# Softmax denominators of the second attention on quarters of the array

### Which function is being tuned?

```python
q = _split_heads(query @ q_w.T + q_b, h) / scale
k = _split_heads(query @ k_w.T + k_b, h)
v = _split_heads(query @ v_w.T + v_b, h)
scores = jnp.einsum('bhqd,bhkd->bhqk', q, k)
attn = jax.nn.softmax(scores.astype(jnp.float32), axis=-1).astype(query.dtype)
ctx = jnp.einsum('bhqk,bhkd->bhqd', attn, v)
```

### Which lines change?

The denominators are made on quarters of the array: 32 columns of ones for each of four matmuls, each over 256 of the 1024 columns of pbuf, so that a quarter of psB's 256 columns holds the sums of one head's 256 queries on 32 partitions. They are issued for two steps at a time, behind the product of the second one, with a counter of their own (t_on) that frees the pbuf, of which there are now five. At the end of a block VectorE copies only the products (128x512), takes the reciprocals straight from psB in two parts of 128x128, and SyncE's queue spreads them with eight transfers inside the core's memory to the 64 partitions of each head; eight steps later VectorE multiplies. The core of the diff:

```diff
-NP1 = 4
+NP1 = 5
...
+def l1_ones_at():
+    at = [[] for _ in range(64 + LAG1 + 1)]
+    for i in range(0, 64, 2):
+        at[i + 3 + (1 if i % 16 == 0 else 0)] += [i, i + 1]
+    return at
+
+def l1_norms_at():
+    at, todo, pv_at = [], [], l1_pv_at()
+    for n in range(64 * 8 + 16):
+        j, i = divmod(n, 64)
+        ended = []
+        if j and i <= LAG1:
+            ended += [4 * (j - 1) + x // 16 for x in pv_at[64 + i] if x % 16 == 15]
+        if j < 8:
+            ended += [4 * j + x // 16 for x in pv_at[i] if x % 16 == 15]
+        parts = []
+        for g in ended:
+            parts.append((g, 0))
+            todo += [(g, 1), (g, 2)] + [None] * 8 + [(g, 3), (g, 4)]
+        if todo and not ended:
+            x = todo.pop(0)
+            parts += [x] if x else []
+        at.append(parts)
+    return at
...
+    def spread(g):
+        e.wait_ge(k.s["v_rc"], 2 * g + 2)
+        if g:
+            e.wait_ge(k.s["v_nr"], g)
+        for q in range(4):
+            for half in range(2):
+                row = 64 * (q // 2) + 32 * half
+                e.dma_start(out=k.rB[row:row + 32, (q % 2) * 256:(q % 2 + 1) * 256],
+                            in_=k.rden[32 * q:32 * q + 32, :]).then_inc(k.s["d_rb"], 16)
+
+    piece(0)
+    piece(1)
+    for n, parts in enumerate(l1_norms_at()):
+        for g, part in parts:
+            if part == 2:
+                spread(g)
+        i = l1_piece_at(n)
+        if i is not None and i + 2 < 128:
+            piece(i + 2)
...
         for hh in range(2):
-            e.matmul(k.psB[hh * 64:(hh + 1) * 64, 0:512],
-                     l1_value(k, kc, j * 128 + hh * 64, 64),
-                     p[:, hh * 512:(hh + 1) * 512], start=(kc == 0), stop=(kc == 15))
-        for hh in range(2):
-            mm = e.matmul(k.psB[hh * 64:(hh + 1) * 64, 512:1024], k.ones64[:],
+            mm = e.matmul(k.psB[hh * 64:(hh + 1) * 64, 0:512],
+                          l1_value(k, kc, j * 128 + hh * 64, 64),
                           p[:, hh * 512:(hh + 1) * 512], start=(kc == 0), stop=(kc == 15))
         mm.then_inc(k.s["t_pv1"], 1)
+
+    def denominators(j, i):
+        n, b, kc = 64 * j + i, i // 16, i % 16
+        if kc == 0 and n:
+            e.wait_ge(k.s["v_rc"], 2 * (4 * j + b))
+        p = k.pbuf1[n % NP1]
+        for q in range(4):
+            mm = e.matmul(k.psB[32 * q:32 * q + 32, 512:768], k.ones64[:, 0:32], p[:, q * 256:(q + 1) * 256],
+                          start=(kc == 0), stop=(kc == 15))
+        mm.then_inc(k.s["t_on"], 1)
...
-            e.tensor_copy(k.acc1[:], k.psB[:, 0:1024]).then_inc(k.s["v_cp"], 1)
-        elif part <= 4:
+            e.tensor_copy(k.acc1[:], k.psB[:, 0:512]).then_inc(k.s["v_cp"], 1)
+        elif part <= 2:
+            e.wait_ge(k.s["t_on"], 16 * (g + 1))
+            if g:
+                e.wait_ge(k.s["d_rb"], 128 * g)
+            c = (part - 1) * 128
+            e.reciprocal(k.rden[:, c:c + 128], k.psB[:, 512 + c:640 + c]).then_inc(k.s["v_rc"], 1)
+        elif part == 3:
+            e.wait_ge(k.s["d_rb"], 128 * (g + 1))
             e.wait_ge(k.s["v_cp"], g + 1)
-            c = (part - 1) * 128
-            e.reciprocal(k.rden[:, c:c + 128], k.acc1[:, 512 + c:640 + c]).then_inc(k.s["v_rc"], 1)
-        elif part == 5:
-            e.wait_ge(k.s["v_rc"], 4 * g + 4)
-            e.tensor_tensor(k.acc1[:, 0:512], k.acc1[:, 0:512], k.rden[:], ALU.mult).then_inc(k.s["v_nr"], 1)
+            e.tensor_tensor(k.acc1[:], k.acc1[:], k.rB[:], ALU.mult).then_inc(k.s["v_nr"], 1)
...
         if n >= NP1:
-            e.wait_ge(k.s["t_pv1"], n - NP1 + 1)
+            e.wait_ge(k.s["t_on"], n - NP1 + 1)
```

More of the change, by code:

```diff
@@ L94 @@
         "v_cl v_i a_i t_i a_pre v_bn0 v_mx0 g_l0 g_n0 v_rt w0_kr w_av "
-        "v_ps v_pa g_pp g_pn a_pn v_xa v_xs v_xg g_q g_ln a_tp v_ob g_ob v_al g_lt a_t1 a_lv v_nr v_qb ").split()
+        "v_ps v_pa g_pp g_pn a_pn v_xa v_xs v_xg g_q g_ln a_tp v_ob g_ob v_al g_lt a_t1 a_lv v_nr v_qb t_on d_rb ").split()
 def allocate(nc, k):
@@ L221, in allocate @@
     k.pbuf1 = [R.take(f"pbuf1{i}", 128, 1024, BF16) for i in range(NP1)]
-    k.acc1 = R.take("acc1", 128, 1024, F32)
-    k.rden = R.take("rden", 128, 512, F32)
+    k.acc1 = R.take("acc1", 128, 512, F32)
+    k.rB = R.take("rB", 128, 512, F32)
     k.sq1 = [R.take(f"sq1{i}", 128, 512, BF16) for i in range(2)]
@@ L250, in allocate @@
     k.atot = R.take("atot", 1, 4, F32)
+    k.rden = R.take("rden", 128, 256, F32)
     R = Region(nc, mid, mid2)
@@ L1423, in l1_pv_at, with l1_piece_at @@
     return at
+def l1_ones_at():
[20 more added lines that the diff above has]
+        at.append(parts)
+    assert not todo
+    return at
+def l1_piece_at(n):
+    j, i = divmod(n, 64)
+    if j < 7:
+        return 16 * j + i // 4 if i % 4 == 3 else None
+    return 112 + i // 2 if j == 7 and i % 2 and i < 32 else None
 def l1_tile(n):
@@ L1507, in l1_sync, with piece @@
     e.wait_ge(k.s["t_tp"], LN_BASE["ln1"] + NT)
-    for i in range(128):
+    def piece(i):
         if i >= 2:
@@ L1631, in l1_tensor @@
     e.wait_ge(k.s["a_lv"], 32)
-    fill, pv_at = l1_fill(), l1_pv_at()
+    fill, pv_at, ones_at = l1_fill(), l1_pv_at(), l1_ones_at()
     def scores(j, i):
@@ L1676, in l1_tensor @@
                 product(j, x)
+            if j and i <= LAG1:
+                for x in ones_at[64 + i]:
+                    denominators(j - 1, x)
+            for x in ones_at[i]:
+                denominators(j, x)
             if j == 7 and i == 40:
@@ L1688, in l1_tensor @@
             product(7, x)
+        for x in ones_at[64 + i]:
+            denominators(7, x)
 def l1_vector(e, k):
@@ L1748, in norm @@
                 e.wait_ge(k.s["v_at"], g)
-            e.tensor_copy(k.acc1[:], k.psB[:, 0:1024]).then_inc(k.s["v_cp"], 1)
-        elif part <= 4:
-            e.wait_ge(k.s["v_cp"], g + 1)
-            c = (part - 1) * 128
-            e.reciprocal(k.rden[:, c:c + 128], k.acc1[:, 512 + c:640 + c]).then_inc(k.s["v_rc"], 1)
-        elif part == 5:
-            e.wait_ge(k.s["v_rc"], 4 * g + 4)
-            e.tensor_tensor(k.acc1[:, 0:512], k.acc1[:, 0:512], k.rden[:], ALU.mult).then_inc(k.s["v_nr"], 1)
+            e.tensor_copy(k.acc1[:], k.psB[:, 0:512]).then_inc(k.s["v_cp"], 1)
[7 more added lines that the diff above has]
+            e.wait_ge(k.s["d_rb"], 128 * (g + 1))
+            e.wait_ge(k.s["v_cp"], g + 1)
+            e.tensor_tensor(k.acc1[:], k.acc1[:], k.rB[:], ALU.mult).then_inc(k.s["v_nr"], 1)
         else:
             e.wait_ge(k.s["v_nr"], g + 1)
-            e.tensor_scalar(k.attn1[:, j * S + b * 512: j * S + (b + 1) * 512], k.acc1[:, 0:512],
+            e.tensor_scalar(k.attn1[:, j * S + b * 512: j * S + (b + 1) * 512], k.acc1[:],
                             k.vb8[:, j:j + 1], None, ALU.add).then_inc(k.s["v_at"], 1)
@@ L1793, in bias_part @@
             e.tensor_tensor(k.obr[:], k.obr[:], k.obh[:], ALU.subtract).then_inc(vo, 1)
-    fill, pv_at, sq_at = l1_fill(), l1_pv_at(), l1_squares()
-    todo = []
+    fill, sq_at, norms_at = l1_fill(), l1_squares(), l1_norms_at()
     for j in range(8):
         for i in range(64):
[L1799 to L1803, removed]
+            for g, part in norms_at[64 * j + i]:
+                if part == 0:
+                    norm(g, part)
             if j < 7:
@@ L1811, in l1_vector @@
                     square(j + 1, x)
[L1812 to L1815, removed]
+            for g, part in norms_at[64 * j + i]:
+                if part:
+                    norm(g, part)
+            if l1_piece_at(64 * j + i) is not None:
+                piece(l1_piece_at(64 * j + i))
             if j == 7:
-                if i % 2 and i < 32:
-                    piece(112 + i // 2)
                 if i == 41:
@@ L1825, in l1_vector @@
                     bias_part((i - 34) // 2)
-    norm(31, 0)
-    for part in range(1, 7):
-        norm(31, part)
+    for parts in norms_at[512:]:
+        for g, part in parts:
+            norm(g, part)
 def l1_scalar(e, k):
```

### What did one profiled run look like?

The page is one execution under the profiler, slowest core; times in us unless marked ns, Lnnn a source line. Parts: engine busy times, 40 slices in busy tenths (PEclk is TensorE's granted clock), DMA queues, the critical chain, the costliest instruction groups (busy, mean ns, idle before and its releaser), DMA issues.

```text
span 2419.9 us, 37999 instructions; the slowest of 8 cores (2410.2 to 2419.9 us)
## 1 busy us (share of the span) xinstructions
PE 2149.8 (89%) x11934; PEld 844.2 (35%) x12069; DVE 1315.0 (54%) x2168; ACT 1368.4 (57%) x1387; POOL 346.3 (14%) x658
## 2 busy tenths in 40 slices
PE   3778888889699999899899999999988789999994
PEld 1322222222344444444433333333323344444441
DVE  4467766667776237201546665655665677444213
ACT  2157667776476325400579999999984466017302
POOL 2100000001532112000300000000003562130002
PEclk9899989999999999999999999999999899999997
DMA  7120001015077772221122221222240257732224
GB/s 190 32 58 16 16 21 23 16 32 159 18 217 213 232 183 70 70 70 44 19 44 66 72 62 57 66 71 67 60 108 18 81 180 219 239 118 79 79 74 152
DMA packets 138151, 218.42 MB, mean 90 GB/s; under 512 B 31876, under 2 KB 69540, under 8 KB 137960
## 3 DMA queue, kind: packets, MB, share of 16 engines
q1 hardware_dynamic: 101400, 168.27, 23.8%
q0 software_dynamic: 36560, 47.72, 8.2%
HBM read 180.56 MB, written 41.94 MB: 92 GB/s over the span
## 4 chain that ended last, share of the span: by engine, by line
PE 69%; DVE 11%; issue 7%; ACT 7%; POOL 3%; DMA 2%; DVEq 0%; ACTq 0%; POOLq 0%; SPq 0%
PE psA L1110 10%; PE psB L1148 9%; PE psA L1148 9%; PE psB L1594 5%; PE psA L1643 5%; PE psB L1110 4%; PE psB L1655 4%; PE psA L729 4%; PE psB L1659 4%; ACT pbuf L913 3%; PE psB L748 3%; PE psA L326 2%; PE psB L752 2%; PE psA L718 2%; PE psA L682 1%
## 5 line engine op out<-in xcount | busy, mean ns | idle before, releaser
L1857 ACT ACTIVATE pbuf<-psA,negb 128x1024 bf16<-128x1024 f32 x512 | 549.7, 1120 | 44.4 <-PE psA L1643 43.1
L913 ACT ACTIVATE pbuf<-psA,nb 128x1024 bf16<-128x1024 f32 (+1 forms) x320 | 300.8, 984 | 113.1 <-PE psA L729 110.5
L1110 PE MATMUL psA<-xT,wb 128*128 128x512 bf16 x1379 | 312.9, 380 | 12.5 <-ACT hbuf L1348 4.8
L1148 PE MATMUL psA<-wb,hbuf 128*128 128x512 bf16 x1002 | 262.4, 379 | 2.6 <-DVE s_ss L1314 1.3
L1148 PE MATMUL psB<-wb,hbuf 128*128 128x512 bf16 x1006 | 263.1, 380 | 0.9
L1655 PE MATMUL psB<-pbuf,v_km 128*64 128x512 bf16 x1024 | 200.9, 386 | 10.8 <-DVE acc L1749 6.4
L1643 PE MATMUL psA<-qpair,kpair 64*128 64x512 bf16 x1024 | 200.2, 386 | 7.6 <-ACT pbuf L1857 2.8
L1659 PE MATMUL psB<-pbuf,ones 128*64 128x512 bf16 x1024 | 198.7, 381 | 0.0
L1110 PEld LDWEIGHTS psA<-xT,wb 128*128 128x128 bf16 x1408 | 136.9, 98 | 176.0 <-issue 16.4
L839 DVE TENSOR_SCALAR pbuf<-pbuf 128x1024 bf16<-128x1024 bf16 (+1 forms) x320 | 118.9, 372 | 109.6 <-ACT pbuf L913 109.4
L729 PE MATMUL psA<-qA,kA 96*128 96x512 bf16 (+1 forms) x320 | 117.6, 367 | 43.4 <-DVE kA L821 21.1
(11 more groups left out here) (222 smaller groups left out, 2951.2 us busy)
## 6 DMA issues: line engine op xcount, KB each, us to landing
wq_scr<-wb POOLq DMA_DIRECT2D x128, 256.0 KB, 5.4
wb<-wq_scr SPq DMA_DIRECT2D x128, 256.0 KB, 2.6
wraw<-w1t SPq DMA_DIRECT2D x32, 512.0 KB, 6.8
wraw<-w2t SPq DMA_DIRECT2D x32, 512.0 KB, 7.1
al_wf<-wupt SPq DMA_DIRECT2D x64, 256.0 KB, 2.7
al_wf<-wdnt SPq DMA_DIRECT2D x64, 256.0 KB, 2.6
wraw<-wupt SPq DMA_DIRECT2D x32, 512.0 KB, 5.1
wraw<-wdnt SPq DMA_DIRECT2D x32, 512.0 KB, 5.4
```

The costliest lines, as they stand in the source:

```text
L913: e.activation(k.pbuf[it.e % NP0][:].rearrange("p (h c) -> p h c", c=512)[:, :, it.off:512], slot.rearrange("p (h c) -> p h c", c=512)[:, ...
L1110: mm = e.matmul(ff_pair(k, hc)[:, th * 512:(th + 1) * 512], f.wb[(p * 64 + 2 * hg + c // 4) % NW][:, (c % 4) * 256 + hx * 128:(c % 4) * 25 ...
L1148: return e.matmul(ff_bank(k, tt), f.hbuf[:, hc * 1024 + tt * 128:hc * 1024 + (tt + 1) * 128], w[:, (hc % 2) * 512:(hc % 2 + 1) * 512], sta ...
L1857: e.activation(k.pbuf1[n % NP1][:], k.psA[:, (n % 2) * 1024:(n % 2 + 1) * 1024], AF.Exp, scale=1.0, bias=k.negb[j % 2][:]).then_inc(k.s["a ...
```

### How fast was the old version?

| what | value |
|---|---|
| time, median of 3 runs | 2423.32 us (2422.8 to 2427.53) |
| the profiled execution's own time | 2421.46 us |
| its span on the slowest core | 2419.9 us |
| TensorE busy | 2149.8 us (89%) |
| ScalarE busy | 1368.4 us (57%) |
| VectorE busy | 1315.0 us (54%) |
| 1440 to 1500 us (second attention): TensorE, ScalarE, VectorE busy | 59.14, 57.27, 38.38 us of 60 |

### Faster or slower?

The edit hardly moved the run time (-0.44%).

The changed kernel takes 2414.13 us (median of 9 runs) against 2423.32 us: the ratio is 0.9956, with a 95% interval of 0.9936 to 0.9975. It is faster by 0.44%, some 11 us (9 us by the two medians), where 24 us were forecast. The runs in which one die's clock was held down are left out of all ratios, but they count in the median times.

What follows compares the result with a forecast made beforehand. TensorE was taken to bound the seven pairs with projections, ScalarE the last pair. The sum was 2423.3 - 47 (quarters) + 25 (division changes) - 5 (copy) + 3 (transfers) = 2399 us, range 2372 to 2424.

Steps and rivals of the forecast that it cites:

- TensorE sets the pace, and ScalarE leaves room: Second attention, seven of eight head pairs: TensorE bounds the 1.157 us step; up to 0.16 us winnable before ScalarE binds.
- Four quarters of half the columns take 0.11 us, and one more change of the array's division in two steps costs 0.11 us: TensorE's denominators: quarters save 0.10 us for 448 steps, 47 us; the added division change, 224 times, gives 25 us back.
- the 5 us of the shorter copy: Block ends: the 1.24 us copy on the chain is halved, counted as 0.2 us for 28 of them, 5 us won.
- VectorE is spared two reciprocals in four, so I expect no wait there: Block ends: VectorE takes two fewer reciprocals of four, so no wait was expected except in the last pair.
- Transfers cost 3 us, and only in the last pair: Last pair, where a transfer already held VectorE for 9.47 us: transfers of the inverses add 3 us; elsewhere no wait.
- the inverses land within eight steps: After each block, transfers of the inverses have eight steps, over 8 us, to land, so no wait outside the last pair.

### Why was the forecast right in its direction and too large?

**The main cause.** The kernel is faster because TensorE, which sets the pace in the first seven pairs of heads of the second attention, needs 2.08 instead of 2.18 us for two steps, when the denominators of two steps are made together on quarters of the array. These pairs became 19.5 us shorter. With the same denominators issued one step at a time the kernel took 2433.5 us, 19.4 us more than with the change and more than before it, while everything else of the change was in place (14.2 us of it in these seven pairs). The other 5.3 us of the 19.5 were still there. How they split was not isolated; one thing that went in these pairs is a wait of TensorE, 5.9 us in all, for a maximum that VectorE takes, and no trace of a changed kernel has it. Of the gain, 8 us were given back to the new transfers: with these left out the kernel took 2406.2 us instead of 2414.1.

**TensorE sets the pace, and ScalarE leaves room: right.** A pair with projections fell from 74.0 to 71.1 us, and to 69.8 us once TensorE no longer waited for reciprocals. The exception is the last six steps of each pair, 42 of the 448 counted: ScalarE sets the pace there, and they took 5.9 to 6.0 us before and after.

**Four quarters of half the columns take 0.11 us, and one more change of the array's division in two steps costs 0.11 us: right.** Eight quarters with the way back to the scores took 0.33 us, four took 0.23 us, so four quarters take 0.10 us. From the product to the denominators it became 0.31 instead of 0.21 us. The Trainium skill, "TensorEngine Tiling (Array Packing)", section "Key Properties", says that a change of tiling mode, not of tile, drains TensorE; the traces agree, with 0.10 to 0.13 us for each. These two terms were to give 22 us together, and with the 5 us of the shorter copy 27 us in the first seven pairs. When both reciprocals were taken right behind the copy, these pairs were 29.6 us shorter than before the change (519.6 to 490.0 us). That this lies so near 27 is in part luck: it holds the 5.9 us of TensorE's old wait for VectorE's maximum, which the forecast did not have. Without them some 24 us are left for the three terms, an estimate from these numbers.

**"VectorE is spared two reciprocals in four, so I expect no wait there": this step failed.** The work became less, but two reciprocals now stand between the end of a block and the next denominators, where before one copy let psB go, in which TensorE adds up products and denominators. In the second and third block of each pair VectorE did other work first, and TensorE waited 0.79 and 0.52 us, 9 us over seven pairs. So 19.5 us came of the forecast 27. Reciprocals taken right behind the copy made the seven pairs 10.1 us shorter; yet the kernel's time stayed at 2413.8 us (the median core's span fell by 6.6 us), and fell by 8 us only where the transfers were gone as well (2406.2 to 2398.2 us). Why the last pair took more of it with the transfers in place, 79.9 instead of 77.8 us, was not isolated.

**Transfers cost 3 us, and only in the last pair: mis-sized.** The last pair grew by 5.1 us and the stretch behind it by 2.8; without the transfers these were 4.6 and 3.7 us shorter again. The forecast asked whether the inverses land within eight steps. It did not ask what the issue of eight transfers does to SyncE's queue, which also fetches the next block's weights in pieces: 5.4 us in which no piece goes out, in a stretch in which VectorE already waited for pieces. VectorE's wait for them grew from 16.8 to 27.4 us, the copy that frees psB came late, and TensorE's waits for VectorE there grew from 5.3 to 9.4 us. Transfers of 8 columns at the same places left the last pair at 77.6 us, so it is not the bytes. The end was overlooked: the last block has no eight steps to hide behind, and VectorE waited 6.42 us for its inverses, where two more reciprocals had taken 1.63 us.

**The sum.** Forecast: 27 us less in seven pairs, 3 us more in the last, 24 in all. Measured: 19.5 less, 5.1 and 2.8 more, 11.6 in all as medians of the cores; by the ratio of 0.9956 it is 10.7 us.

### What carries over to other kernels?

Price a change of the array's division like an instruction (0.10 us here), and batch the work that needs it: the same quarters lost 10 us one step at a time and won 9 us two at a time. When a result is spread by small transfers, price the issue of the transfers (5.4 us for eight here) and look at what else leaves by that queue; "lands in time" is not enough, and the last use, with nothing behind it to hide in, is to be counted by itself. When a buffer is freed earlier by taking work out of a copy, look for the next instruction that now frees it.

### What was not expected of the hardware?

Eight transfers of 32 partitions inside the core's memory took 5.37 us to issue with 32 KB each and 5.38 us with 1 KB each, about 0.67 us for one, while a single piece of 256 KB from the device's memory shows 0.33 us in the same queue.

In the traces of the changed kernel and its variants the stretch from the last exponential to the end differs from core to core by 3.5 to 6.5 us, though the cores' work there is the same (by 1.6 us in the kernel before): without transfers 594.9 us on one core, with a granted clock of 0.965 over the span, and 600.3 us on another, with 0.961. The clock alone does not tell them apart: a third core, with 0.961 too, took 594.7 us. This has its part in which core ends last; what sets it off was not looked into.
